# Two graph attention layers on one core: projections and transposes moved to every second chunk, the output norm to the chunks between

## What was changed

All of it acts in the first layer. The query and key projections go to every second chunk from the 8th of each pair of heads (8, 10, ... 22); the transposes to every second chunk from 24 to 38 of the batch; the post to every second chunk from 15 to 29, that is between the projections and then between the transposes. ScalarE's part of the post moves from the end of its step to between the two exponentials of the step, VectorE's part from behind the clips of its step to ahead of them. The 16 rows of `make_h` go one to a chunk from chunk 20 on (three to a chunk before), those of `make_o` one to a chunk from chunk 8 of pr = 1 (two before). The loads of the post's input rows are all queued ahead of the copies that build the stacked keys and queries, and GpSimd's two small additions follow the post. In the last batch ScalarE's copy of the transposed h follows the transposes.

```diff
-    POST = 3 * NCH
+    QK, TURN, POST, NEXT_H = 8, 24, 15, 20
...
+    def every_second(c, begin, count):
+
+        k, rest = divmod(c - begin, 2)
+        return k if not rest and 0 <= k < count else None
+
+    def posts_ahead(b, cc):
+
+        return G_WO * (b - 1) + min(G_WO, (cc - POST) // 2 + 1)
...
# sync
             if not first:
-                for k in range(RING):
+                for k in range(G_WO):
                     load_ring(b, k)
-            stack_behind(2 * JC * b * C_PR, j_qk1(b, first) + G_QK, b)
+            stack_behind(2 * JC * b * C_PR, j_qk1(b, first) + G_QK)
...
# scalar, behind(ch)
-            if c // NCH == 2 and (pr == 0 or nxt):
-                k = c % NCH
+            k = every_second(c, QK, G_QK)
+            if k is not None and (pr == 0 or nxt):
...
-            if pr == 0 and 19 <= c < 25:
-                if c == 19:
+            if NEXT_H <= cc < NEXT_H + NT:
+                if cc == NEXT_H:
                     act.wait_ge(shift_ready, b + 2)
-                for t in range(3 * (c - 19), min(3 * (c - 18), NT)):
-                    make_h(t)
-            k = (ch % C_B - POST) // 2
-            if (ch % C_B - POST) % 2 == 0 and 0 <= k < G_WO and not first:
+                make_h(cc - NEXT_H)
+            if pr == 1 and NCH <= c < NCH + NT:
...
+                make_o(c - NCH)
+
+        def norm_behind(ch):
+
+            b, pr, c = place(ch)
+            first, cc = b == 0, ch % C_B
+            k = every_second(cc, POST, G_WO)
+            if k is not None and not first:
                 if k == 0:
                     act.wait_ge(shift_o_ready, b)
-                    act.wait_ge(behind_free, j_qk1(b, first) + G_QK + 1)
                 else:
                     act.wait_ge(pair_done, G_WO * (b - 1) + k)
+                at, turned = every_second(cc - 1, QK, G_QK), every_second(cc - 1, TURN, G_TR)
+                act.wait_ge(behind_free, (j_qk1(b, first) + at if turned is None else j_tr(b, first) + turned) + 2)
                 post(k, pj[:])
...
# scalar, step(ch)
                 invert(ch - 3)
+            if 2 <= ch < CHUNKS:
+                norm_behind(ch - 2)
             if ch < CHUNKS:
                 make_p(JC * ch + 1)
...
# vector, behind(ch)
+            g = every_second(c, QK, G_QK)
+            if g is not None and (pr == 0 or nxt):
...
+            g = every_second(ch % C_B, TURN, G_TR)
+            if g is not None and nxt:
...
# vector, step(ch)
+            if 3 <= ch < CHUNKS:
+                post_behind(ch - 3)
             if ch < CHUNKS:
                 dve.wait_ge(both_ready, ch + 1)
...
             if 3 <= ch < CHUNKS + 3:
-                post_behind(ch - 3)
                 normalise(ch - 3)
...
# tensor, behind(ch)
-            if ib == 2 and (pr == 0 or nxt):
+            cc = ch % C_B
+            k = every_second(c, QK, G_QK)
+            if k is not None and (pr == 0 or nxt):
                 j = j_qk0(b, first) if pr else j_qk1(b, first)
+                if pr == 0 and b and cc > POST:
+                    pe.wait_ge(pair_done, posts_ahead(b, cc - 1))
...
-            if pr == 1 and ib == 1:
-                if k == 0 and b:
-                    pe.wait_ge(pair_done, G_WO * b)
+            k = every_second(cc, TURN, G_TR)
+            if k is not None:
+                if b:
+                    pe.wait_ge(pair_done, posts_ahead(b, cc - 1))
                 pe.wait_ge(h_ready, (b + 1) * NT + 4 * (k // KT) + 4)
```

More of the change, by code:

```diff
@@ L320, in load_ring, with stack_behind @@
             sp.dma_start(xr[:, k % RING, :, :], rows_of(x, b - 1)[:, 2 * k:2 * k + 2, :]).then_inc(xr_in[k % RING], 16)
[L322 to L327, removed]
+        def stack_behind(t0, halves):
             sp.wait_ge(behind_free, halves + 1)
@@ L333, in stack_behind @@
             stack_k(slice(0, N // 2), k_begun)
-            load_pairs(3, 4)
             sp.wait_ge(scores_ready, t0 + 4 * NT)
@@ L337, in stack_behind @@
             stack_q(slice(3 * IW, N), q_stacked)
-            load_pairs(4, G_WO)
         def batch(b, first, nxt):
@@ L360, in batch @@
             if nxt:
-                stack_behind(JC * (2 * b + 1) * C_PR, j_qk0(b, first) + G_QK, 0)
+                stack_behind(JC * (2 * b + 1) * C_PR, j_qk0(b, first) + G_QK)
         sp.wait_ge(group_free, 4 + G_TR + G_QK)
@@ L430, in _ @@
             add_tiles(ch)
-            k = (ch % C_B - POST - 1) // 2
-            if b and (ch % C_B - POST) % 2 and 0 <= k < G_WO:
+            k = every_second(ch % C_B, POST + 1, G_WO)
+            if b and k is not None:
                 add_beta(b, k)
-            if pr == 1 and 20 <= c < 20 + G_WO:
-                add_bias(b, c - 20)
+            k = every_second(c, 12, G_WO)
+            if pr == 1 and k is not None:
+                add_bias(b, k)
         for ch in range(CHUNKS - 4, CHUNKS):
@@ L517, in behind @@
                 make_rstd(2 * b + 1, rstd_x)
-            if pr == 0 and 19 <= c < 25:
-                if c == 19:
-                    act.wait_ge(shift_ready, b + 2)
-                for t in range(3 * (c - 19), min(3 * (c - 18), NT)):
-                    make_h(t)
-            k = (ch % C_B - POST) // 2
-            if (ch % C_B - POST) % 2 == 0 and 0 <= k < G_WO and not first:
+            cc = ch % C_B
+            k = every_second(cc, TURN, G_TR)
+            if k is not None and not nxt:
+                act.wait_ge(behind_ready, j_tr(b, first) + k + 1)
+                nc.scalar.activation(hT[:, k % KT, (k // KT) * IW:(k // KT + 1) * IW], pj[:], ACT.Copy,
+                                     accum_out=s.h_part[:, k % KT, k // KT:k // KT + 1]).then_inc(behind_free, 1)
@@ new lines, in behind @@
+            if NEXT_H <= cc < NEXT_H + NT:
+                if cc == NEXT_H:
+                    act.wait_ge(shift_ready, b + 2)
+                make_h(cc - NEXT_H)
+            if pr == 1 and NCH <= c < NCH + NT:
+                if c == NCH:
+                    act.wait_ge(o_in, 16 * b + 16)
+                    act.wait_ge(kept, b + 1)
+                make_o(c - NCH)
[4 more added lines that the diff above has]
+            if k is not None and not first:
@@ L539, in second_layer @@
-        def second_layer(c):
[L541 to L545, removed]
+        def second_layer(c):
             if c == SCALE + 1:
@@ L733, in behind @@
                 make_shift(2 * b + 1)
-            if ib == 2 and (pr == 0 or nxt):
[L735 to L739, removed]
+            g = every_second(c, QK, G_QK)
+            if g is not None and (pr == 0 or nxt):
+                dve.wait_ge(hi_ready, (2 * b + pr + 1) * G_QK + g + 1)
+                low_half(g, 1 - pr, pj[:]).then_inc(behind_free, 1)
+            g = every_second(ch % C_B, TURN, G_TR)
+            if g is not None and nxt:
+                dve.wait_ge(behind_ready, j_tr(b, first) + g + 1)
+                move_hT(g, pj[:]).then_inc(behind_free, 1)
             if pr == 1 and ib == 3 and nxt:
@@ L799, in post_behind @@
             b = ch // C_B
-            k, odd = divmod(ch % C_B - POST, 2)
-            if b and not odd and 0 <= k < G_WO:
+            k = every_second(ch % C_B, POST, G_WO)
+            if b and k is not None:
                 post(b - 1, k, pj[:]).then_inc(pair_done, 1)
@@ L1033, in behind @@
                 turn_h(k, pj[:]).then_inc(behind_ready, 1)
+            k = c % NCH
             if pr == 1 and ib == 3 and nxt:
```

## The program it belongs to

```python
# layer 0
h = jnp.maximum(_layernorm(x, axis=-1), 0.0)
q, k, v = (h @ W.T + b, split into 4 heads, for Wq, Wk, Wv)
scores = einsum(q, kc) / sqrt(64)              # keys in chunks of 256
scores = where(mask == 0, -10.0, clip(scores, -10.0, 10.0))
attn = softmax(scores, axis=-1)                # inside each chunk of 256 keys
ctx = einsum(attn, vc)                         # summed over the chunks
out = ctx @ Wo.T + bo + h
out = (out - mean(out)) * rsqrt(var(out) + EPS) * gamma + beta
x = x + out
# layer 1
h = jnp.maximum(_layernorm(x, axis=-1), 0.0)
q = h @ W
e = leaky_relu(e_src[:, :, None] + e_dst[:, None, :])
attn = softmax(where(adj > 0, e, -9e15), axis=2)
x = x + elu(einsum(attn, q))
```

## The kernel as it stood

| what | value |
|---|---|
| median time | 4213.24 us |
| profiled execution's own time | 4213.07 us |
| its span in the profile | 4211.3 us |
| TensorE matmul busy | 4080.8 us, 97% |
| VectorE busy | 3368.0 us, 80% |
| ScalarE busy | 2552.8 us, 61% |
| GpSimd busy | 1937.3 us, 46% |
| granted TensorE clock, mean | 0.997 |
| chain that ended last | TensorE 69%, VectorE 19%, ScalarE 7%, issue 3% |
| logarithm (ScalarE L484), mean of one | 582 ns |

### Its profile

One profiled execution on the slowest core, in us unless ns is written; L12 is line 12 of the kernel. 1 busy time (PEld: TensorE's weight loads), 2 busy tenths in 40 slices (PEclk: granted clock), 3 DMA queues, 4 the chain that ended last, 5 costly groups with the idle time before them and its releaser, 6 DMA issues.

```text
span 4211.3 us, 110452 instructions
## 1 busy us (share of the span) xinstructions
PE 4080.8 (97%) x48149; PEld 1506.1 (36%) x48149; DVE 3368.0 (80%) x3678; ACT 2552.8 (61%) x4301; POOL 1937.3 (46%) x1104
## 2 busy tenths in 40 slices
PE   6999999999999999999999999899999999999998
PEld 2334334334333333333333334233333333333332
DVE  7776776786786786786786776989898988989898
ACT  6886887887887887787797797332323232222320
POOL 1787787686787686687687687000000000000000
PEclk9999999999999999999999999999999999999999
DMA  7012022022022022022022031312112120202020
GB/s 285 20 34 59 22 64 59 22 64 59 17 69 59 7 78 59 2 84 59 2 84 59 2 87 48 109 51 58 57 46 81 27 85 21 81 21 81 21 71 21
DMA packets 261458, 235.77 MB, mean 56 GB/s; under 512 B 141808, under 2 KB 230256, under 8 KB 254832
## 3 DMA queue, kind: packets, MB, share of 16 engines
q1 hardware_dynamic: 260976, 228.70, 18.8%
HBM read 140.31 MB, written 38.01 MB: 42 GB/s over the span
## 4 chain that ended last, share of the span: by engine, by line
PE 69%; DVE 19%; ACT 7%; issue 3%; DMA 1%; POOL 0%; SPq 0%; DVEq 0%; POOLq 0%
PE s_bank L889 24%; PE s_bank L948 15%; PE s_bank L1701 14%; DVE s_stacks L1519 8%; PE s_bank L1705 7%; DVE s_tiles L663 5%; PE s_bank L958 4%; ACT s_tiles L472 3%; PE s_bank L1644 2%; ACT s_part L496 2%; PE s_bank L1668 1%; DVE s_stats L1490 1%; DVE s_part L676 1%; PE s_bank L881 1%; DVE s_stats L624 1%
## 5 line engine op out<-in xcount | busy, mean ns | idle before, releaser
L393 POOL TENSOR_TENSOR s_tiles<-s_tiles 128x1024 f32<-128x1024 f32 x512 | 1220.3, 2383 | 688.4 <-PE s_bank L958 514.2
L1519 DVE SCALAR_TENSOR_TENSOR s_stacks<-s_tiles,s_wv,s_limit 128x2048 f32<-128x2048 f32 x512 | 1184.9, 2346 | 125.5 <-PE s_bank L1705 122.4
L472 ACT ACTIVATE s_tiles<-s_tiles 128x1024 f32<-128x1024 f32 x1024 | 1057.2, 1055 | 286.7 <-DVE s_tiles L663 272.9
L663 DVE SCALAR_TENSOR_TENSOR s_tiles<-s_bank,s_limit 128x1024 f32<-128x1024 f32 x1024 | 1201.7, 1215 | 27.5 <-PE s_bank L889 26.6
L889 PE MATMUL s_bank<-s_stacks 128*32 128x512 f16 x16384 | 985.9, 379 | 19.7 <-DVE s_tiles L663 14.9
L1701 PE MATMUL s_bank<-s_stacks,s_v 128*32 128x512 f32 x8192 | 979.7, 596 | 21.4 <-DVE s_stacks L1519 19.9
L948 PE MATMUL s_bank<-s_tiles,s_v 128*32 128x512 f32 x8192 | 972.9, 593 | 26.6 <-DVE s_part L676 19.7
L889 PEld LDWEIGHTS s_bank<-s_stacks 128*32 128x32 f16 x16384 | 448.3, 97 | 590.6 <-issue 140.9
L496 ACT ACTIVATE s_part<-s_bank 64x512 f32<-64x512 f32 x1024 | 606.5, 592 | 20.2
L676 DVE TENSOR_TENSOR s_part<-s_bank,s_part 128x512 f32<-128x512 f32 x448 | 309.0, 690 | 384.5 <-ACT s_part L496 382.9
L1329 POOL PARTITION_ALL_REDUCE s_top<-s_dmax x7 | 2.9, 408 | 1331.7 <-DVE s_dmax L1508 1164.0
(11 more groups left out here) (130 smaller groups left out, 2524.4 us busy)
## 6 DMA issues: line engine op xcount, KB each, us to landing
s_stacks<-s_stacks SPq DMA_DIRECT2D x256, 128.0 KB, 2.3
s_tiles<-s_rows SPq DMA_DIRECT2D x32, 1024.0 KB, 6.9
s_h<-x SPq DMA_DIRECT2D x32, 512.0 KB, 5.5
s_h<-x SPq DMA_DIRECT2D x8, 2048.0 KB, 9.4
s_o<-x SPq DMA_DIRECT2D x8, 2048.0 KB, 8.6
s_o<-x SPq DMA_DIRECT2D x32, 512.0 KB, 4.2
out<-s_o SPq DMA_DIRECT2D x32, 512.0 KB, 3.8
a_xr<-x SPq DMA_DIRECT2D x56, 256.0 KB, 3.3
```

The costliest lines, as they stand in the source:

```text
L393: nc.gpsimd.tensor_tensor(both[:, ch % 2, :, :], e[:, s, :, :], e[:, s + 1, :, :], ALU.add).then_inc(both_ready, 1)
L472: nc.scalar.activation(tile, tile, ACT.Exp, scale=float(D) ** -0.5).then_inc(p_ready, 1)
L663: nc.vector.scalar_tensor_tensor(e[:, slot(at), :, :], sc[:, 2 * (jt % 2):2 * (jt % 2) + 2, :], -EDGE, spread(limit[:, jt % NT, ib * IW:(i ...
L1519: nc.vector.scalar_tensor_tensor(p[:, jt % PB, :], r[:, n, :], q[:, n, jt:jt + 1], mask[:, jt, :], ALU.max, ALU.mult).then_inc(p_ready, 1)
```

## A guess before measuring

TensorE was taken to stay the limit; of 15 us a batch lost beside post and statistics, about 4 would remain, saving about 10 in each of seven batches, less in the first: about 70 us, so 4145 us, range 4110 to 4190.

## On the chip

The edit hardly moved the run time (+0.42%).

The changed kernel takes 4232.04 us (median of 5 runs, 4229.63 to 4232.59) against 4213.24 us: a ratio of 1.0042, 95% interval 1.0031 to 1.0053. It is slower by about 19 us, where 68 us less was forecast. The profiled execution took 4230.49 us, its span is 4228.7 us, the granted TensorE clock 0.997 as before.

What follows compares the result with a forecast made beforehand.

Steps and rivals of the forecast that it cites:

- The norm's 16 chunks lose 0.6 us each, 9 to 10 us a batch: In the post chunks, with ScalarE and GpSimd full: some 16 lose about 0.6 us each, 9 to 10 a batch.
- The row statistics lose 5 us a batch, which projections beside them will hide: In 8 statistics chunks, TensorE busy 10.42 of 11 without projections: about 5 us lost a batch.
- A pair of one projection and one plain chunk takes TensorE 9.3 us and ScalarE, with the norm, 8.8: TensorE stays the limit: In projection pairs with the post: TensorE's 9.3 us exceeds ScalarE's 8.8, so TensorE still sets the pace.
- The pairs with transposes need about 9 us: Post between transposes: ScalarE needs about 9 us against 8.2, so four pairs still lose about 4 us a batch.
- The way to the other side that was named: Bank shared by projection and post: 16 hand-overs a batch each delay TensorE 1.5 us, about 4310 us; chance of slower 0.07.

## Looking back

### Why the prediction was wrong

Forecast was 4145 us, by a gain of 70 us; measured were 4232.04 us against 4213.24 us, ratio 1.0042 (1.0031 to 1.0053).

The main cause: where the change puts the output norm, ScalarE's and VectorE's part of it costs three times what it did. With that work of the first seven batches left out, the kernel before took 4188.47 us and the changed one 4152.46 us. So it cost 26.2 us where it stood and 79.6 us where it stands now, 53.4 us more, and that outweighs the 36.0 us that the new places of all the other work save.

Point by point:

- **The norm's 16 chunks lose 0.6 us each, 9 to 10 us a batch.** The mechanism was there, the size was not. The rows that the forecast used give 7.3 us (two chunks in 8.51 us, against 3.8 us each), and against the first batch, which has no norm, those chunks took 6.6 us longer (68.4 against 61.8 us). Leaving out ScalarE's and VectorE's part of the norm won 26.2 us in the kernel before, 3.7 us in each of seven batches, and GpSimd, whose part stayed in, was then busy without a gap (16.83 of 16.83 us over four chunks). There was less to win than was counted.
- **The row statistics lose 5 us a batch, which projections beside them will hide.** At most half of it shows. Without the norm, the stretch with the statistics and the first projections (chunks 8 to 25) fell from 92.4 to 89.9 us a batch; how much of that is the statistics' is open, since the first batch, which has none, gained 3.6 us there. A larger gain, 4.6 us a batch, lies in chunks 42 to 55, where the next batch's projections were spread out and the forecast counted nothing; the chunks between, which took in the transposes, lost 2.8 us, and the last eight won 0.7. That the sum, 5.0 us a batch, is what was forecast for the statistics, is luck.
- **A pair of one projection and one plain chunk takes TensorE 9.3 us and ScalarE, with the norm, 8.8: TensorE stays the limit.** This is the step that failed. 9.3 us is right for pairs without the norm (9.34 us in the first batch), but with it the pair took 10.72 us and no engine was full: in 11 us TensorE was busy 10.11, ScalarE 8.86, VectorE 8.32. Adding up each engine's work leaves out what waits for what. ScalarE's norm stands between two exponentials, VectorE's stands after it and ahead of the next clips, and ScalarE's next exponential waits for that clip. From clip to clip this closes a chain of 10.72 us across the two engines, and the scores of TensorE wait for the clip: its idle time that ended with a clip rose from 14.9 to 40.9 us.
- That the time lies in this chain was shown by dose. With VectorE's multiplication by gamma left out (0.70 us in each of 56 places), the kernel took 4195.65 us, 0.65 us less for each. With the norm's operands moved to SBUF, VectorE's two operations grew by 2.22 us on the mean and the kernel took 4376.64 us, 2.58 us more for each; how much of that is VectorE's alone was not separated, as the granted TensorE clock fell too, from 0.997 to 0.977.
- **The pairs with transposes need about 9 us.** They took 10.4. The sum used too little for a row of h (0.585 us on ScalarE; with two of them ScalarE's terms make 9.4), and again had no chain in it: 7.75 us of ScalarE's instructions in order, 1.42 us of VectorE's norm, 1.25 us of clip. In the last batch ScalarE's copy of the transposed h, 0.60 us, stands in the same chain, and those pairs took 11.0 to 11.3 us. That batch grew from 320.3 to 327.8 us, the six before it by about 2 us each; without the norm it gained 1.5 us, and the six 5.0 each, so that some 3.5 us of its loss have another cause, which these runs don't show.
- **The way to the other side that was named** was TensorE waiting 1.5 us at each of the 16 hand-overs of the one bank. The norm's place between exponentials and ahead of clips was named too, but got no term. The hand-over hardly shows in the changed kernel: TensorE's matmuls waited 1.9 us for the norm from 1100 to 1187 us. And with the norm out of the bank, the pairs with projections in which VectorE kept its speed took 11.03 and 11.04 us, against 10.99, so the hand-over was not what held them up. But the bank stands right behind the chain. With VectorE's norm put back behind the clips, TensorE waited 10.7 us for it in that stretch and the kernel took 4234.57 us, 2.5 us more than the changed kernel. And with ScalarE's high half of the projection moved ahead of the second exponential in four chunks a batch, the kernel took 4225.74 us, 6.3 us less where the chain alone let 30 be expected, since in the pair that gained most ScalarE's own order then closed a chain of 10.39 us.

What stays open: no kernel was run with a second bank for the norm and its operands in PSUM, so for the pairs with transposes the hand-over by itself was not measured. Of the 53.4 us, how much comes from each of the two moves inside a step was not separated further than by putting VectorE's back.

### What to carry to other kernels

Where two engines feed each other in program order, add up the chain from one instruction back to the same one a period later, across both engines, before comparing the sums of each engine's work: here no engine was full and the chain set the time. Before moving work to a place where "there is room", take all of it out of both kernels: its price in the old place bounds what moving it can win, and its price in the new one is known before it is tuned. Where the order of one instruction is changed and nothing moves, look for a second chain of the same length, which took over here twice.

### What was not expected of the hardware

VectorE's multiplication of 128x512 f32 took 0.70 us with one operand in PSUM and 1.37 us (mean of 56) with all in SBUF, its addition 0.69 and 2.24 us. It was not the place of the operands by itself: with all of them in SBUF, the 12 additions that began before GpSimd's took 0.69 us too. The others ended 0.54 to 0.56 us after a GpSimd addition that had begun before them. GpSimd's own addition grew from 2.39 to as much as 2.90 us. So moving operands out of PSUM to free a bank cost far more here than the bank was worth.
